# Gathered rows: eight places per tile and eight more shared by four tiles, and a reordered beginning

### Which function is being tuned?

```python
# x: 4096 x 128 float32; adj: 4096 x 4096 int32, about 16 ones per row; W: 128 x 128; a: 256 x 1
h = relu(layernorm(x))                          # over the 128 features, eps 1e-5
x = x + max over j with adj[i, j] != 0 of h[j]  # 0 where a row has no neighbour
h = relu(layernorm(x))
Wh = h @ W
e = leaky_relu(Wh @ a[:128] + (Wh @ a[128:]).T, 0.2)
p = softmax(where(adj > 0, e, -9e15), axis=1)
out = x + elu(p @ Wh)
```

### What does the change do?

Each tile keeps eight gathered places of its own. What a row has beyond eight is coded with its tile's number (`store`) and, once per group of four tiles, the row's eight largest codes are chosen (`choose`), decoded and gathered into eight places shared by the four tiles, of which two are always gathered. `share` takes shared place k into the maximum of each of the four tiles, as a scalar_tensor_tensor on 128x128 with a 0/1 owner factor. The sum with `x` and the norm follow once per group. The shared places are set to zero once, and `zero` on ScalarE is gone. GpSimd's loop over tiles is unrolled, and the count matmul and its reads are done once per group. At the beginning GpSimd norms chunks 2 and 3 of `x`, and the first tile's first two products are issued ahead of the second tile's transposes. At the end of the tiles `begin_attention` stands behind the last tile's ScalarE work, and the last group's shared rows are merged within the first block of the attention.

```diff
...
-SURE = 8
+OWN = 8
+OVER = SLOTS - OWN
+SHARED = 8
+SURE = 2
...
-        G = sb("G", [P, 2, SLOTS, D])
+        G = sb("G", [P, T, D])
+        own_rows = G[:, 0:2 * OWN].rearrange("p (b k) d -> p b k d", b=2)
+        shared_rows = G[:, 2 * OWN:T].rearrange("p (b k) d -> p b k d", b=2)
         acc = sb("acc", [P, 3, GB, D])
         half_max = sb("half_max", [P, 2 * D])
-        row_max = sb("row_max", [P, D])
+        row_max = sb("row_max", [P, 2, GR, D])
...
+            for c in range(LATE, XC):
+                sp.wait_ge(h_late, c - LATE + 1)
+                sp.dma_start(rows(h_rows)[:, c * XT:(c + 1) * XT], h_sb[:, c * XT:(c + 1) * XT]).then_inc(h_stored, 16)
...
+            pool.memset(G[:, 2 * OWN:T], 0.0).then_inc(over_zero, 1)
+
+            for c in range(LATE, XC):
+                pool.wait_ge(shift_ready, c + 1)
+                for t in range(c * XT, (c + 1) * XT):
+                    last = pool.tensor_scalar(h_sb[:, t, :], x_sb[:, t, :], rstd[:, t:t + 1], shift[:, t:t + 1], ALU.mult, ALU.add)
+                last.then_inc(pool_scaled, 1)
+                pool.wait_ge(pool_scaled, c - LATE + 1)
+                pool.drain()
+                pool.tensor_scalar(h_sb[:, c * XT:(c + 1) * XT], h_sb[:, c * XT:(c + 1) * XT], 0.0, None, ALU.max).then_inc(h_late, 1)
...
-            with pool.Fori(0, T // 2) as i:
-                for b in range(2):
-                    pool.wait_ge(lists_ready, 2 * i + b + 1)
-                    pool.wait_ge(zeroed, 2 * i + b + 1)
-                    pool.sem_inc(turn, 1)
-                    for k in range(SURE - 2):
-                        gather(b, k)
-                    n = pool.value_load(n_slots[0:1, b:b + 1], min_val=0, max_val=SLOTS)
-                    for k in range(SURE - 2, SURE):
-                        gather(b, k)
-                    gather_while(b, SURE, n)
+                    gather_shared(g, k)
+                    if k + 1 < SHARED:
+                        gather_while(g, k + 1, n)
+
+            for t in range(T):
+                g, q = t // GR, t % GR
+                pool.wait_ge(lists_ready, t + 1)
+                if t >= 2:
+                    pool.wait_ge(merged, t - 1)
+                for k in range(OWN):
+                    gather_own(t, k)
+                if q == GR - 1:
+                    pool.wait_ge(shared_listed, g + 1)
+                    if g >= 2:
+                        pool.wait_ge(sharing, GR * SHARED * (g - 1))
+                    n = pool.value_load(n_slots[0:1, g % 2:g % 2 + 1], min_val=0, max_val=SHARED)
+                    for k in range(SURE):
+                        gather_shared(g, k)
+                    gather_while(g, SURE, n)
...
-            def zero(t):
-                if t >= 2:
-                    act.wait_ge(merged, t - 1)
-                act.memzero(G[:, t % 2, SURE:, :]).then_inc(zeroed, 1)
...
             norm_x(1)
             relu_x(0)
             norm_x(2)
+            relu_x(1)
             norm_x(3)
-            relu_x(1)
             take_sign(0)
-            relu_x(2)
             take_T(0, 0)
             take_T(0, 1)
-            relu_x(3)
             take_Q(0, 0)
...
-            zero(0)
...
-                if not more:
-                    begin_attention()
-                    scale_Wh(0, EARLY // 2)
-                if t:
-                    zero(t)
+                if q == 1 and g >= 2:
+                    root(g - 2)
                 if more:
                     take_Q(t + 1, 3)
-                if q == 0 and g >= 2:
+                if q == 2 and g >= 2:
                     copy_h2T(g - 2)
-            scale_Wh(EARLY // 2, EARLY)
+                if q == 3 and g >= 2:
+                    copy_Wh(g - 2)
+            begin_attention()
+            scale_Wh(0, EARLY)
...
                     if t:
-                        pe.wait_ge(slots_known, t)
+                        pe.wait_ge(counted, t)
+                    if t % GR == 1 and t >= GR:
+                        pe.wait_ge(slots_known, t // GR)
...
+            def turn_counts(g):
+                pe.wait_ge(pooling, len(POOL) * (g + 1))
+                pe.wait_ge(counted, min(GR * (g + 1) + 1, T))
+                pe.matmul(p_key[0:1, KEYS:KEYS + P], n_shared[:, g:g + 1], ident[:], start=True, stop=True).then_inc(most_turned, 1)
...
+            for c in range(2):
+                rows_of_first(0, c)
             turn_signs(1, 0)
             turn_signs(1, 1)
             for t in range(T):
                 g, q = t // GR, t % GR
                 more = t + 1 < T
-                rows_of_first(t, 0)
+                if t:
+                    rows_of_first(t, 0)
                 if more:
...
+            def store(t):
+
+                V.scalar_tensor_tensor(code[:, t % GR, :], node[:, OWN:], float(N * (t % GR) + 1), taken[:], ALU.add, ALU.mult).then_inc(listing, 1)
+
+            def choose(g):
+                wait_list(GR * g + GR - 1, "stored")
+                V.max(chosen[:], code[:].rearrange("p q k -> p (q k)")).then_inc(pooling, 1)
+
+            def number(g):
+                wait_pool(g, "chosen")
+                V.tensor_scalar(less[:], chosen[:], -1.0, None, ALU.add)
+                V.tensor_scalar(none_left[:], chosen[:], 0.5, None, ALU.is_lt)
+                V.tensor_scalar(some_left[:], chosen[:], 0.5, None, ALU.is_gt, ALU.add, accum_out=n_shared[:, g:g + 1]).then_inc(pooling, 1)
+
+            def split_number(g):
+                wait_pool(g, "numbered")
+                V.tensor_scalar(shared_node[:], less[:], N - 1, None, ALU.bitwise_and)
+                V.tensor_scalar(of_tile[:], less[:], 12, None, ALU.logical_shift_right).then_inc(pooling, 1)
+
+            def own_tile(g):
+                wait_pool(g, "split")
+                V.scalar_tensor_tensor(shared_idx[:, g % 2, :], none_left[:], zero_row[:], shared_node[:], ALU.mult, ALU.max)
+                V.tensor_tensor(owner[:, g % 2], of_tile[:].unsqueeze(1).to_broadcast([P, GR, SHARED]), tile_no[:], ALU.is_equal).then_inc(pooling, 1)
+
+            def most_rows(g):
+                dve.wait_ge(most_turned, g + 1)
+                V.tensor_reduce(n_most[:], p_key[0:1, KEYS:KEYS + P], axis=X, op=ALU.max).then_inc(slots_known, 1)
+
+            def slots(g):
+                dve.wait_ge(slots_known, g + 1)
+                then(V.tensor_scalar(n_slots[:, g % 2:g % 2 + 1], n_most[:], float(SURE), float(SHARED), ALU.max, ALU.min))
+
+            def landing(g):
+                b = g % 2
+                then(V.scalar_tensor_tensor(landed[:, b:b + 1], n_slots[:, b:b + 1], 16.0, landed[:, b:b + 1],
+                                            ALU.mult, ALU.add).then_inc(shared_listed, 1))
 
             def merge(t, part):
+                rows_of = own_rows[:, t % 2, part * GB:(part + 1) * GB, :].rearrange("p k d -> p (k d)")
                 if part == 0:
-                    dve.wait_ge(rows_landed, t + 1)
+                    dve.wait_ge(own_landed[t % 2], 16 * OWN * (t // 2 + 1))
                     dve.wait_ge(first_used, NB * (t + 1))
+                    V.tensor_tensor(acc_of(t), acc_of(t), rows_of, ALU.max).then_inc(merging, 1)
                 else:
-                    wait_merge(t, f"part{part - 1}")
-                last = V.tensor_tensor(acc_of(t), acc_of(t), G[:, t % 2, part * GB:(part + 1) * GB, :].rearrange("p k d -> p (k d)"), ALU.max)
-                if part == SLOTS // GB - 1:
-                    last.then_inc(merged, 1)
-                else:
-                    last.then_inc(merging, 1)
+                    wait_merge(t, "part0")
+                    V.tensor_tensor(acc_of(t), acc_of(t), rows_of, ALU.max).then_inc(merged, 1)
 
...
+                V.tensor_tensor(row_max[:, t // GR % 2, t % GR, :], half_max[:, 0:D], half_max[:, D:2 * D], ALU.max).then_inc(merging, 1)
+
+            def share(g, k):
+
+                b = g % 2
+                if k == 0:
+                    wait_merge(GR * g + GR - 1, "quarter")
+                    dve.wait_ge(shared_landed, g + 1)
+                for q in range(GR):
+                    if k:
+                        dve.wait_ge(sharing, GR * (SHARED * g + k - 1) + q + 1)
+                    V.scalar_tensor_tensor(row_max[:, b, q, :], shared_rows[:, b, k, :], owner[:, b, q, k:k + 1],
+                                           row_max[:, b, q, :], ALU.mult, ALU.max).then_inc(sharing, 1)
+
+            def add_rows(g):
+                tiles = slice(GR * g, GR * (g + 1))
+                dve.wait_ge(sharing, GR * SHARED * (g + 1))
+                V.tensor_tensor(x_sb[:, tiles, :], x_sb[:, tiles, :], row_max[:, g % 2], ALU.add).then_inc(final, 1)
+
...
                 of = t - 2
                 g, q = t // GR, t % GR
                 collect(t, 0)
-                if of >= 1:
-                    moments(of - 1)
+                if q == 0 and g >= 1:
+                    choose(g - 1)
                 find_most(t)
                 if of >= 0:
```

(172 more changed lines are left out.)

127 lines of the change are left out of this document (60 added, 67 removed).

### What did one profiled run look like?

The page is one execution under the profiler, slowest core; times in us unless marked ns, Lnnn a source line. Parts: engine busy times, 40 slices in busy tenths (PEclk is TensorE's granted clock), DMA queues, the critical chain, the costliest instruction groups (busy, mean ns, idle before and its releaser), DMA issues.

```text
span 780.3 us, 21576 instructions
## 1 busy us (share of the span) xinstructions
PE 649.9 (83%) x8727; PEld 576.0 (74%) x8727; DVE 585.9 (75%) x1602; ACT 469.3 (60%) x565; POOL 375.6 (48%) x379
## 2 busy tenths in 40 slices
PE   0479888789879899869899988688989998997992
PEld 0257676677768778758677776588989998997992
DVE  6646878777968978858888887788559759758873
ACT  4889889788979999969999997632220002002001
POOL 4006777777677667775767677660004004004000
PEclk9999999999989999979999999899999999999997
DMA  9735766665755757655756754660051033000001
GB/s 326 246 122 188 278 225 205 251 234 193 279 210 195 276 206 261 240 187 203 271 199 233 264 182 138 228 247 1 2 194 49 2 119 125 1 2 9 20 1 30
DMA packets 36817, 129.52 MB, mean 166 GB/s; under 512 B 6752, under 2 KB 19296, under 8 KB 32624
## 3 DMA queue, kind: packets, MB, share of 16 engines
q1 hardware_dynamic: 22288, 104.99, 35.8%
q0 software_dynamic: 10272, 21.06, 8.8%
q10 hardware_dynamic: 4160, 2.10, 0.9%
HBM read 107.09 MB, written 21.04 MB: 164 GB/s over the span
## 4 chain that ended last, share of the span: by engine, by line
PE 31%; issue 22%; POOL 18%; DVE 15%; ACT 7%; DMA 4%; POOLq 2%; DVEq 0%; ACTq 0%; SPq 0%
POOL G L391 18%; PE psB L810 12%; PE psA L810 11%; DVE weights L1183 6%; DMA G<-h_rows,idx 3%; DVE acc L938 3%; PE psB L702 3%; ACT arena L429 3%; PE psA L673 1%; PE psA L663 1%; ACT arena L442 1%; ACT r_all L456 1%; ACT arena L436 1%; PE psB L685 1%; POOLq L408 1%
## 5 line engine op out<-in xcount | busy, mean ns | idle before, releaser
L391 POOL DMA_INDIRECT G<-h_rows,idx x321 | 339.0, 1056 | 171.9 <-issue 147.0
L702 PE MATMUL psB<-h,arena 128*128 128x128 bf16 x3072 | 218.6, 223 | 39.2 <-DVE acc L938 36.5
L702 PEld LDWEIGHTS psB<-h,arena 128*128 128x128 fp8e4 x3072 | 186.4, 100 | 75.9 <-DVE acc L938 56.0
L1183 DVE SCALAR_TENSOR_TENSOR weights<-r_all,lam,arena 128x1024 f32<-128x1024 f32 x128 | 178.9, 1428 | 39.8 <-PE psA L810 21.5
L938 DVE TENSOR_TENSOR acc<-acc,psB 128x512 f32<-128x512 f32 x224 | 152.0, 678 | 57.5 <-PE psB L702 56.3
L442 ACT ACTIVATE arena<-psA 128x1024 fp8e4<-128x1024 f32 x128 | 131.3, 1026 | 32.9 <-PE psA L673 32.1
L436 ACT ACTIVATE arena<-psA 128x1024 fp8e4<-128x1024 bf16 x128 | 130.5, 1027 | 22.4 <-PE psA L663 20.9
L810 PE MATMUL psA<-Whg,weights 128*128 128x129 f32 x1024 | 120.2, 280 | 10.5 <-DVE weights L1183 10.5
L810 PEld LDWEIGHTS psA<-Whg,weights 128*128 128x128 f32 x1024 | 118.7, 196 | 12.3 <-issue 10.3
L810 PE MATMUL psB<-Whg,weights 128*128 128x129 f32 x1024 | 115.9, 275 | 8.3 <-DVE weights L1183 8.3
L810 PEld LDWEIGHTS psB<-Whg,weights 128*128 128x128 f32 x1024 | 114.8, 192 | 9.4 <-issue 5.5
(11 more groups left out here) (139 smaller groups left out, 542.2 us busy)
## 6 DMA issues: line engine op xcount, KB each, us to landing
arena<-in_adj SPq DMA_DIRECT2D x32, 2048.0 KB
maskT_rows<-arena SPq DMA_DIRECT2D x32, 512.0 KB
arena<-maskT_rows SPq DMA_DIRECT2D x4, 4096.0 KB, 14.3
G<-h_rows,idx POOLq DMA_INDIRECT x321
x_sb<-in_x SPq DMA_DIRECT2D x4, 512.0 KB, 6.1
h_rows<-r_all ACTq DMA_DIRECT2D x4, 512.0 KB, 6.0
out<-h SPq DMA_DIRECT2D x3, 512.0 KB, 3.2
out<-h SPq DMA_DIRECT2D x2, 256.0 KB, 2.3
```

The source lines that it names most:

```text
L391: pool.indirect_dma_start(G[:, b, k, :], None, h_ext, bass.IndirectOffsetOnAxis(ap=idx[:, b, k:k + 1], axis=0), bounds_check=N + P - 1, oo ...
L702: last = pe.matmul(p_G[c % 2][:, s * P:(s + 1) * P], first[:, t % 2, j, :], h3[:, j, part, :], start=part == 0, stop=part == 2)
L1183: V.scalar_tensor_tensor(weights[:, n % WB, :].rearrange("p (i r) -> p i r", i=SB), r_all[:, SP_ROWS * s:SP_ROWS * (s + 1)].rearrange("p ( ...
```

### How fast was the old version?

| what | value |
|---|---|
| time, median of 3 runs | 781.99 us (781.17 to 782.86) |
| profiled execution: its time, its span | 782.47 us, 780.3 us |
| mean granted TensorE clock, share of full speed | 0.969 |
| busy, share of span: TensorE / VectorE / ScalarE / GpSimd | 83% / 75% / 60% / 48% |
| chain that ended last, by engine | PE 31%, issue 22%, POOL 18%, DVE 15%, ACT 7%, DMA 4% |
| first copy of a tile's product into `acc` (L935): first tile, last tile | at 48.63 us, at 493.49 us |
| first weight tile of the attention stage (L1183) | at 509.21 us |
| VectorE scalar_tensor_tensor on 128x1024 (L1183), x128 | mean 1428 ns |

### What happened to the run time?

Run time went up by 8.3%.

The changed kernel takes 846.31 us (median of 4 runs, 845.27 to 851.5), the kernel before 782.42 us beside it: a ratio of 1.0832 (95% interval 1.0785 to 1.0879), 64 us slower. The profiled execution took 846.9 us and spans 845.2 us; the mean granted TensorE clock fell from 0.969 to 0.908. Every ratio here counts fast runs alone, those within 1.5% of the fastest of their kernel, which leaves out runs of one experiment only.

The account below looks back on a forecast made before the run. Tiles were taken as paced by gathers and the engines' lockstep, and after the change bound by the lockstep at 13.2 us. The sum was 782 - 36 (tiles) - 6 (beginning) + 6 (end) = 746 us, between 733 and 766 us.

Parts of the forecast that it names:

- GpSimd needs some 11.5 us: Tile stage: 8.7 gathers per tile, at about 1.06 us and 0.3 us between them, keep GpSimd some 11.5 us.
- the lockstep: Tile stage: ScalarE, TensorE and VectorE in step bound a tile at 13.2 us, 31 x 1.15 = 36 us less.
- The shared operations: VectorE in the tile stage: 32 small operations per group at an estimated 0.2 us each, 1.6 us a tile.
- My way to be slower: Chained shared operations cost 0.35 us each, VectorE paces tiles at over 14.5 us, end longer: 790 us; chance of slower 0.06.
- The end: After the tiles: first weights about 2 us later, last shared merges stop the weights; 6 us more in all.
- The beginning: Ahead of the first tile's copies: two normings of 3.2 us off ScalarE onto idle GpSimd, about 6 us less.

### Why was the prediction wrong?

The forecast was 746 us, 36 us less. It came out 64 us slower.

**The main cause: the change also removed a wait that kept the 2 MB loads of `adj` out of the way of the gathers.** Before, the queue that issues these loads stood, in every tile, until the rows about to be merged had landed, and only then started the next load. The change reads the number of landed rows once per group, and with that call the stop went from three tiles in four. The load now starts while the gathers are in flight; at one merge the last gather's rows were there 7.55 us after its record ended, where it had been 1.7 us at one of the kernel before. VectorE, in order, waited 80.2 us for rows between tiles 2 and 31 in place of 35.4 us. With a wait for the tile's own rows put back ahead of the load, and nothing else, the changed kernel (the paced kernel from here on) took 783.1 us, and the waits were 15.4 us. Where VectorE waited over 0.3 us, the rows were used 5.8 to 8.8 us after the last gather's record in the changed kernel (15 merges) and 2.5 to 4.8 us after it in the paced one (6 merges). With the load moved ahead of that wait in the kernel before, and nothing else, it took 842.7 us, 60 us more than before, and the waits were 85.0 us. A smaller part of the loss goes with the place of the shared gathers: issued behind the next tile's own gathers, without the pacing wait, they gave 830.3 us, 16 us less. That edit also moves the one stop per group a tile later, so which of the two gave it is open.

**The step that failed** was "GpSimd needs some 11.5 us" per tile, from which I took it that gathered rows would cease to be last and that a tile would take 13.2 us, bound by the lockstep; it took 16.47 us. I priced gathers by their records on GpSimd alone, about 1.06 us and 0.3 us between them. That price held (1.025 us, and 283 gathers), but it is the cost of issuing them. When the rows land depended, by the two runs with the load's place changed, on what else the DMA engines carried, and the loads' place in their queue was in the diff: the per-tile `tell_landed(t - 2)` replaced by one per group. I read it as work removed, not as an order removed. The Trainium skill says the same of the record in the page "Perfetto Trace Analysis", section "DMA Instruction — SWDGE (GPSIMD)": the reported end is when the descriptors have been generated, not when the data has moved. This trace agrees: record ended at 270.25 us, rows used at 277.80 us.

**The lockstep was mis-sized as well.** I expected 13.2 us per tile once the gathers were out of the way, by taking the zeroing off ScalarE, two merges off VectorE and most of TensorE's waits for the count. But the kernel before already stood at 13.23 us per tile without its waits for rows; that reading was to be had before the change. The changed one stands at 13.70 us, the paced one at 13.54 us. ScalarE's busy time per tile did fall, from 12.8 us to 11.8 us in the paced kernel, but VectorE's, which I had put level near 11.5 us, rose from 11.5 to 12.2 us. So what was taken off these engines bought nothing that can be seen; what was there to be won were the waits for rows, 35.4 us, and of these the paced kernel won 20 us and gave 9 us back in longer tiles.

**The shared operations**, the 256 small ones by which VectorE takes the shared rows into the maximum, cost more than my 0.2 us: four took 1.13 us, 0.28 us each, or 0.345 us by their records. It was no matter for the tiles while rows were late: cut to one column, which left 0.60 us of the 1.13, the changed kernel took 844.4 us. With the pacing wait back the same cut gave 772.2 us against 783.1, about 11 us; of the 8.9 us between the two profiled spans 5.4 us lie between tiles 2 and 31 (0.19 us each), 2.0 us in the end, and 1.5 us ahead of tile 2, where no shared operation runs. My way to be slower, a VectorE at over 14.5 us a tile, was thus not the way it went.

**The end** was put at 6 us more and measured 6.3 us more, but in part by luck. The first weights did not come 2 us later, as I had it: they came 1.8 us earlier behind tile 31's first copy (13.9 against 15.7 us). The first of the four attention blocks, from its first weight tile to its last, took 73.0 us on VectorE where it had taken 65.1 us, and 68.1 us with the shared operations cut to one column; the other blocks took what they had. Forty shared operations lie in it, 8 of the last group but one and 32 of the last, as forecast. On this timeline of the changed kernel are the last group's 32 shared operations in one go and TensorE's gap behind them (4.21 us; another of 4.52 us lies ahead of 577.16 us):

```profile
591.42 8.48 DVE L1150 SCALAR_TENSOR_TENSOR row_max<-G,owner,row_max 128x128 f32<-128x128 f32 x32
...
604.19 12.60 PE L861 MATMUL psA<-Whg,weights 128*128 128x129 f32 x96 [4.21 <-DVE weights L1308]
```

In the paced kernel the end was 9.6 us longer than before, which with the tiles it had won made 783 us, the time of before.

**The beginning** was to give 6 us and gave nothing by tile 2. ScalarE did have its normings taken off, and the first product's copy came 4.6 us earlier (44.03 against 48.63 us). But GpSimd needs far longer for them, and the chain runs through them. The timeline of the changed kernel's beginning:

```profile
17.05 6.32 POOL L423 TENSOR_SCALAR r_all<-x_sb,rstd,shift 128x128 f32<-128x128 f32 x8 [0.40 <-DVE shift L969]
...
23.56 2.98 POOL L427 TENSOR_SCALAR r_all<-r_all 128x1024 f32<-128x1024 f32 x1 [0.19 <-POOL r_all L423]
...
26.54 7.62 POOL L423 TENSOR_SCALAR r_all<-x_sb,rstd,shift 128x128 f32<-128x128 f32 x8
...
37.13 0.69 DVE L978 CAST h<-r_all 128x1024 bf16<-128x1024 f32 x1 [4.16 <-POOL r_all L427]
...
42.45 2.72 PE L745 MATMUL psB<-h,arena 128*128 128x128 bf16 x24
...
44.97 1.91 PE L704 MATMUL psA<-ident_b,arena 128*128 128x128 bf16 x16
...
50.95 3.63 ACT L482 ACTIVATE arena<-arena 128x4096 bf16<-128x4096 int32 x1
```

and the second tile's transposes in the kernel before:

```profile
45.32 1.89 PE L663 MATMUL psA<-ident_b,arena 128*128 128x128 bf16 x16 [2.63 <-ACT arena L429]
```

A chunk takes GpSimd 9.3 to 10.4 us, ScalarE 3.2 us. VectorE splits the last chunk of `h` into its bf16 parts only when GpSimd is done with it, at 37.13 us, and the first tile's products, which need it, run from 42.45 us. The change issues them ahead of the second tile's transposes, so those start at 44.97 us, though the second tile's sign mask was ready by 35.9 us; before, they stood behind that mask and started at 45.32 us. Of the 4.6 us, 0.35 us were left there. The third tile's `adj` load did start late, at 37.55 us in place of 23.74 us, behind the stores of GpSimd's rows; but ScalarE took up that tile's sign mask at 50.95 us without a wait, 1.5 us earlier than before, so the load held nothing up. This is read from the traces; no run changed the beginning alone.

**What stays open:** which chain of hand-overs between TensorE, ScalarE and VectorE holds a tile at 13.2 to 13.7 us when rows are in time. With the shared gathers also behind the next tile's own the paced kernel took 777.9 us, VectorE waited only 6.0 us for rows between tiles 2 and 31, and a tile still took 13.93 us. In the paced kernel VectorE is the busiest engine over 200 to 300 us, at 88.6 of 100 us, ahead of TensorE at 87.3. With the shared operations cut to one column as well none is full (busy and instructions of PE, PEld, DVE, ACT, POOL, then granted clock, DMA share, GB/s):

```profile
200.00:300.00 100.00, 87.54 (x1478) 75.93 (x1476) 82.58 (x358) 86.22 (x89) 64.83 (x64) 0.97 0.64 226
```

### What carries over to other kernels?

A wait on a queue orders everything behind it. Before a wait is dropped or made rarer, list what the same queue issues next, and ask what that will run beside; if a large load was held back by it, keep the hold with a wait of its own. Small gathers that somebody is about to need should not share the DMA engines with a 2 MB load that is needed later: here the order of the two was worth 60 us of 782. And before taking work off engines in lockstep, subtract the waits from the period: what is left is all that their work can account for, and if it already equals the forecast, the work removed is not what is paid for.

### What did the runs show that I had not expected?

- A gather's rows were there 1.7 us after its record ended with no load running (276.83 to 278.50 us of the kernel before), and 7.55 us after with loads of 2 MB on 85% and 73% of the DMA engines (270.25 to 277.80 us of the changed one). Beside the loads the gathers moved 109 packets in 8 us, where the seven issued make about 224. The Trainium skill, page "DMA: Bandwidth & Descriptors", section "Issuing engines are not separate DMA queues", says that DMAs run on the same 16 engines whoever issues them and interleave; the trace agrees in that both queues moved packets in these stretches.
- TensorE's granted clock fell with the gaps: 0.88 over 200 to 300 us of the changed kernel, with TensorE busy 77 of 100 us, against 0.97 and 90 us before; in the paced kernel it was back at 0.97. Behind its gap of 6.4 us ahead of 279.55 us, 12 matmuls took 1.46 us where 0.84 us is usual, and the granted clock was at its lower level, 1.2 GHz, for the next 3.3 us, as the view by stretches shows (columns as above):

```profile
279.50:282.80 3.30, 3.25 (x31) 3.26 (x32) 3.30 (x13) 0.90 (x1) 1.61 (x2) 0.50 0.16 48
```

So late rows were paid a second time, though TensorE's busy time in the tile stage grew by only about 5 us (392.6 against 387.9 us).
- GpSimd needed 0.79 us for a 128x128 float32 tensor_scalar with two per-row factors, and 2.98 us for one on 128x1024.
